# Counting edges four columns a product, and five rearrangements around it, in a graph and attention kernel

## The diff under test

- The counting one-hots have digits of 24 and 124 values instead of 48 and 62, and four columns of edges go into one product of 496 columns: 32 products a chunk. The first 16 of chunk i-1 stand ahead of the transposes of the maxima of batch i, the other 16 between the transposes and the shifted scores.
- Rounds of the owners' lists are 80 wide instead of 40; their one-hots are summed by TensorE with an identity instead of by GpSimd's tree of additions.
- The maxima of the left-overs move from attention batch 0 to the time before the shares; their one-hots are made 16 a block.
- GpSimd makes three parts of the sort key. It also waits for the edges before it gives the signal that the constants are ready.
- All four window buffers are loaded without waiting for a buffer's use.
- Expert products take 496 columns in place of 372, the bias goes in by one float32r product of 33 rows, settling products are dropped, and two of six units are ahead of the first chunk.

```diff
-    BA, BR = 40, 16
+    BA, BR = 80, 16
 # GpSimd
+            pool.wait_ge(e_in, 16)
+            nc.gpsimd.tensor_scalar(e_low, e_src, float(KS - 2), 1.0, ALU.min, ALU.add)
+            nc.gpsimd.tensor_scalar(e_sign, e_src, float(MV), -0.5, ALU.is_lt, ALU.add)
+            nc.gpsimd.tensor_scalar(e_kept, e_dst, float(MV), None, ALU.is_lt)
+            pool.drain()
+            nc.gpsimd.tensor_tensor(e_sign, e_sign, e_kept, ALU.mult).then_inc(m_ready, 1)
+            nc.gpsimd.tensor_copy(ident_b[:, :], ident[:, :])
...
-            with pool.Fori(0, n_list[0]) as i:
-                pool.wait_ge(own_oh[0], i + 1)
-                added(half_a, oho[0], BA // 2).then_inc(own_oh_used[0], 1)
...
 # ScalarE
+            for n in range(2):
+                experts(0, n)
             act.wait_ge(self_arg, 1)
             nc.scalar.activation(wself[:, :, :], wself[:, :, :], ACT.Exp)
...
 # VectorE
+            with dve.Fori(0, n_left) as i:
+                for j in range(BR // RC):
+                    V.max(m8[:, :], left)
+                    dve.drain()
+                    V.match_replace(left, m8[:, :], left, 0.0)
+                    V.tensor_copy(left_l[:, bass.ds(BR * i + RC * j, RC)], m8[:, :])
+                    dve.drain()
+            dve.wait_ge(share_ps, 1)
+            for n in range(2):
+                V.tensor_reduce((share0, share)[n][:, :], ps[:, 5 + n, 0:4 * P].rearrange("p (s o) -> p o s", s=4), AX.X, ALU.add)
...
-                    if v < DA:
-                        ins = V.tensor_scalar(oha[:, c % 2, :, v, :], halves(digit[:, 0, at]), float(v), None, ALU.is_equal)
+                    if v < U:
+                        d, oh, m = digit[:, 0, at], oha[c % 2][:, :, v, :], v
                     else:
-                        ins = V.tensor_scalar(ohb[:, c % 2, :, v - DA, :], halves(digit[:, 1, at]), float(v - DA), None, ALU.is_equal)
+                        d, oh, m = digit[:, 1, at], ohb[c % 2][:, :, v - U, :], v - U
+                    ins = V.tensor_scalar(oh, d.rearrange("p (j n) -> p j n", j=4), float(m), None, ALU.is_equal)
...
-                    with dve.Fori(0, n_left) as n:
-                        for k in range(2):
-                            left_octet(n, k)
+                    with dve.Fori(0, n_left) as n:
+                        left_block(n)
 # TensorE
+                        for s in range(0, oh.shape[1], 4):
+                            ins = mm(ps[:, 5 + n, 0:4 * P], ident_b[:, :], oh[:, s:s + 4, :].rearrange("p s o -> p (s o)"),
+                                     start=False, stop=False)
...
-            def count(c, first=0, last=HC // 2):
+            def count(c, first=0, last=HC // 4):
...
-                    ins = mm(hist, oha[:, c % 2, :, :, n].rearrange("p j v -> p (j v)"),
-                             ohb[:, c % 2, :, :, n].rearrange("p j v -> p (j v)"), start=False, stop=False)
+                    ins = mm(hist, oha[c % 2][:, :, :, n].rearrange("p j v -> p (j v)"),
+                             ohb[c % 2][:, :, :, n].rearrange("p j v -> p (j v)"), start=False, stop=False)
...
             for i in range(B):
                 scores(i)
+                if i >= 1:
+                    count(i - 1, 0, HC // 8)
                 pe.wait_ge(nm_ready, i + 1)
                 for t in range(T):
                     ins = mm(ps[0:33, 4 + t // 3, P * (t % 3):P * (t % 3) + P], nmx[:, t, :], ident[0:P, 0:P],
                              start=True, stop=True)
                 ins.then_inc(m_ps, 1)
+                if i >= 1:
+                    count(i - 1, HC // 8, HC // 4)
                 shifted_scores(i)
-                if i >= 1:
-                    count(i - 1)
...
+            pe.wait_ge(crow_in, 1)
+            for n in range(2):
+                hidden(0, n)
+                experts(0, n)
...
-                    for n in range(2 * E):
-                        if n >= 4:
-                            pe.wait_ge(hid_ev, 4 * E * i + (2 * E * k + n - 3))
-                            settle(n % 4, w1[:, n // 2, :])
...
+                    hidden(2 * i, k + 2)
                     sums(i, k)
...
-                        mm(ps[0:P, at, 0:E * C], ones[0:1, 0:P], b2_row[:, :], start=True, stop=False)
+                    mm(ps[0:P, bank, c0:c0 + E * C], ones33[:, :], b2r[:, :], start=True, stop=False)
...
+                    experts(2 * i, k + 2)
```

More of the change, by code:

```diff
@@ L81, in audio_tower @@
     BIG = 1.0e38
-    DA, DB, DP = 48, 62, 64
-    assert DA * DB == M and 2 * DB == P
+    DP = 32
     HC = 128
@@ L148, in audio_tower @@
         o0 += 3 * NW
[L149 to L154, removed]
+        oho_b = tok[:, o0:o0 + BA * P // 4].bitcast(BF16).rearrange("p (s o) -> p s o", s=BA // 2)
+        o0 += BA * P // 4
+        assert o0 <= HC * P // 2
         big = sb("big", [128, E * NW + G * E * C])
@@ L215, in audio_tower @@
         posi = sb("posi", [128, BA], I32)
[L216 to L219, removed]
+        lk = sb("lk", [128, BR])
+        lu = sb("lu", [128, BR])
+        lp = sb("lp", [128, BR])
+        ident_b = sb("ident_b", [128, 128], BF16)
         spare = ebuf[:, 1, :].bitcast(F32)
@@ L265, in audio_tower @@
         zcol = sb("zcol", [C, 1])
-        xw_all = big[:, 0:2 * T * WIN * C].rearrange("p (a t s c) -> p a t s c", a=2, s=WIN, c=C)
-        xw = xw_all[0:P]
+        XW = T * WIN * C
+        xw_all = [a.rearrange("p (t s c) -> p t s c", s=WIN, c=C)
+                  for a in (big[:, 0:XW], big[:, XW:2 * XW], tok[:, HC * P // 2 - XW:HC * P // 2], tok[:, 0:XW])]
+        xw = [a[0:P] for a in xw_all]
         PT = big[0:P, 0:T * NW].rearrange("p (t n) -> p t n", t=T)
-        HH = big[:, 0:E * NW].rearrange("p (e n) -> p e n", e=E)
+        HH = big[:, 0:E * 4 * P].rearrange("p (e n) -> p e n", e=E)
         Oe = big[0:P, E * NW:E * NW + G * E * C].rearrange("p (g e c) -> p g e c", e=E, c=C)
@@ L306, in audio_tower @@
         e_in = sem("e_in")
-        xw_in = [sem("xw_in0"), sem("xw_in1")]
-        xw_used = sem("xw_used")
+        xw_in = [sem(f"xw_in{n}") for n in range(B)]
+        m_ready = sem("m_ready")
         wT_ps = sem("wT_ps")
@@ L457, in _ @@
             load(w2[:, :, :], W2.rearrange("e f c -> f e c"))
-            load(b2_row[:, :], row(b2, E * C, 1))
+            for r in (0, 32):
+                load(b2_rows[r:r + 1, :], row(b2, E * C, 1))
             load(wsig[:, :], sig_W)
@@ L463, in _, with fetch @@
             sp.dma_start(src_table[0:1, :], empty_row[:, :]).then_inc(T_out, 16)
[L465 to L470, removed]
-                        for k in range(2):
[L472 to L487, removed]
+            def fetch(b, p0, p1, t0, t1):
+                sp.dma_start(xw_all[b][p0:p1, t0:t1].rearrange("p t s c -> p t (s c)"),
+                             bass.AP(x.tensor, (b * L + t0 * P + p0) * C, [[C, p1 - p0], [P * C, t1 - t0], [1, WIN * C]]))\
+                    .then_inc(xw_in[b], 16)
+            for b in range(2):
+                fetch(b, 0, 128, 0, T)
+            sp.wait_ge(sc_ps, 2 * WIN)
+            sp.wait_ge(share_ps, 1)
+            fetch(2, 0, 128, 0, T)
+            fetch(3, 0, 128, 0, T - 1)
+            fetch(3, 0, 112, T - 1, T)
+            fetch(3, 112, PV, T - 1, T)
+            sp.wait_ge(chunks_ready, 1)
+            n_chunks2 = sp.value_load(ni[0:1, 4:5], min_val=PAIRS + 1, max_val=NE // (2 * SC))
+            sp.wait_ge(zf_ready, 1)
+            with sp.Fori(0, n_chunks2) as i:
+                for k in range(2):
+                    sp.dma_start(routed_chunks[bass.ds(2 * i + k, 1), :, :].rearrange("a p s -> p (a s)"),
+                                 zfill[:, :]).then_inc(filled, 16)
             sp.wait_ge(routed_all, 1)
@@ L546, in _ @@
             pool.wait_ge(rounds_ready, 2)
-            n_list = [pool.value_load(ni[0:1, n:n + 1], min_val=2 - n, max_val=m) for n, m in enumerate((RA // BA, REST // BR))]
+            n_list = [pool.value_load(ni[0:1, n:n + 1], min_val=1, max_val=m) for n, m in enumerate((RA // BA, REST // BR))]
             def go():
@@ L597, in scatter @@
                                                  kint[:, j:j + 1], None).then_inc(sent, 16)
-            pool.wait_ge(pos_ready[0], 1)
-            scatter(0, slice(0, BA), BA)
-            with pool.Fori(1, n_list[0]) as i:
+            with pool.Fori(0, n_list[0]) as i:
                 pool.wait_ge(pos_ready[0], i + 1)
-                pool.wait_ge(sent, 16 * BA * i)
                 go()
-                scatter(0, bass.ds(BA * i, BA), BA)
+                scatter(bass.ds(BA * i, BA), BA)
+                pool.wait_ge(sent, 16 * BA * i + 16 * BA)
+                go()
             with pool.Fori(0, n_list[1]) as i:
                 pool.wait_ge(pos_ready[1], i + 1)
-                pool.wait_ge(sent, 16 * BA * n_list[0] + 16 * BR * i)
                 go()
[L610 to L613, removed]
+                scatter(bass.ds(RA + BR * i, BR), BR)
```

(129 more changed lines are left out.)

169 lines of the change are left out of this document (59 added, 110 removed).

## What the kernel has to compute

```python
h = _L0_tok_ref(x, ...)                        # additive attention in a window of 9
h = h + _L0_attn_ref(_layernorm(h), ...)       # softmax attention, 4 batches of 742 rows
h = h + _L0_ffn_ref(_layernorm(h), ..., edge_index)   # GAT scores of 4 experts, top 2, expert MLPs
h = h + _L1_attn_ref(_layernorm(h), q_weight)  # sigmoid attention
h = h + _L1_ffn_ref(_layernorm(h), weight, bias)      # product in logarithms
# in the third:  M = 16*1024 nodes as declared, here the 4*742 = 2968 rows of h
e = leaky_relu(a_src[src] + a_dst[dst]); ee = exp(e - segment_max(e, dst)[dst])
alpha = ee / (segment_sum(ee, dst)[dst] + 1e-16)
agg = segment_sum(h[src] * alpha, dst) + b_gat
# src and dst are 262144 random edges in 0..16383 and one self loop a node
```

## The kernel as it stood

| what | value |
| --- | --- |
| time, median of 3 | 892.59 us (889.79 to 900.54) |
| the profiled execution | 897.85 us, its span 896.1 us |
| TensorE busy | 581.1 us (65%), 2466 products |
| VectorE busy | 537.4 us (60%), 1307 instructions |
| GpSimd busy | 300.4 us (34%) |
| ScalarE busy | 171.4 us (19%) |
| granted TensorE clock from 136 to 490 us | 0.50 to 0.68 of full speed |

### Profiler output for the unedited kernel

How to read it: one execution, slowest core, us unless ns; L and a number is a source line. 1 busy time by engine, 2 the same in 40 slices (tenths; PEclk the granted TensorE clock), 3 DMA queues, 4 the chain that set the end, 5 groups by cost and what they waited for, 6 DMA issues and landing times.

```text
span 896.1 us, 7716 instructions
## 1 busy us (share of the span) xinstructions
PE 581.1 (65%) x2466; PEld 434.3 (48%) x2466; DVE 537.4 (60%) x1307; ACT 171.4 (19%) x245; POOL 300.4 (34%) x257
## 2 busy tenths in 40 slices
PE   2979500101875889899899713889998324069973
PEld 2657400001653867778687601556465211058863
DVE  5978979797388451514705318664847694941544
ACT  1212200000121020010200202041241110035654
POOL 1000563786772060000000188787786500000000
PEclk9989855555655555775655655657657566569996
DMA  4500000050000000000000010010011100000001
GB/s 132 177 3 0 1 0 3 1 156 2 1 0 1 0 2 1 0 1 1 0 1 1 12 8 6 6 6 5 5 6 4 5 0 0 0 1 1 0 1 35
DMA packets 21295, 13.12 MB, mean 15 GB/s; under 512 B 17175, under 2 KB 17556, under 8 KB 21006
## 3 DMA queue, kind: packets, MB, share of 16 engines
q1 hardware_dynamic: 14846, 9.47, 3.8%
q0 software_dynamic: 6144, 1.16, 2.7%
q10 hardware_dynamic: 272, 2.10, 0.6%
HBM read 11.47 MB, written 1.10 MB: 14 GB/s over the span
## 4 chain that ended last, share of the span: by engine, by line
PE 43%; DVE 30%; issue 10%; DVEq 4%; ACT 4%; POOLq 3%; POOL 2%; DMA 2%; SPq 0%; ACTq 0%
PE ps L1527 6%; PE ps L1594 5%; PE ps L1639 5%; DVE eroom L1269 4%; PE ps L1659 4%; PE ps L1454 4%; PE ps L1691 4%; DVE eroom L1274 3%; PE ps L1657 2%; POOL gs L617 2%; DVE room L972 2%; PE ps L1580 2%; PE ps L1584 2%; PE ps L1568 1%; DVE eroom L972 1%
## 5 line engine op out<-in xcount | busy, mean ns | idle before, releaser
L617 POOL DMA_INDIRECT gs<-src_table,sidx x96 | 154.3, 1607 | 194.1 <-DMA src_table<-tok 156.0
L596 POOL DMA_INDIRECT routed<-kint,posi x96 | 112.2, 1169 | 30.9 <-issue 30.9
L1454 PE MATMUL ps<-ident,tok 124*64 124x124 f32 (+1 forms) x168 | 28.4, 352 | 104.4 <-DVE tok L1055 87.7
L1639 PE MATMUL ps<-eroom,ident 124*124 124x480 f32 x96 | 52.9, 716 | 42.5 <-DVE eroom L1274 42.5
L1454 PEld LDWEIGHTS ps<-ident,tok 124*64 124x64 f32 (+1 forms) x168 | 27.4, 204 | 105.6 <-issue 64.1
L1594 PEld LDWEIGHTS ps<-big 124*124 124x124 f32 (+1 forms) x288 | 60.0, 326 | 3.9 <-issue 3.7
L1594 PE MATMUL ps<-big 124*124 124x65 f32 (+1 forms) x288 | 60.7, 411 | 0.6 <-issue 0.6
L1639 PEld LDWEIGHTS ps<-eroom,ident 124*124 124x124 f32 x96 | 22.4, 241 | 73.6 <-DVE eroom L1274 47.9
L1527 PE MATMUL ps<-tok,room 128*128 128x124 bf16 x256 | 54.6, 388 | 0.0
L1649 PE MATMUL ps<-tok,w 64*128 x64 | 46.6, 868 | 5.0 <-DVE wcl L1215 2.7
L1527 PEld LDWEIGHTS ps<-tok,room 128*128 128x128 bf16 x256 | 42.9, 169 | 11.3 <-issue 1.1
(11 more groups left out here) (391 smaller groups left out, 1176.0 us busy)
## 6 DMA issues: line engine op xcount, KB each, us to landing
big<-in_x_dram SPq DMA_DIRECT2D x3, 1728.0 KB, 8.6
ebuf<-in_L_ffn_edge_index_dram ACTq DMA_DIRECT2D x1, 2048.0 KB, 8.5
routed<-kint,posi POOLq DMA_INDIRECT x96
gs<-src_table,sidx POOLq DMA_INDIRECT x96, 3.0
big<-in_x_dram SPq DMA_DIRECT2D x1, 1440.0 KB
tok<-in_x_dram SPq DMA_DIRECT2D x6, 125.0 KB
out_dram<-h SPq DMA_DIRECT2D x4, 168.0 KB
w<-in_L_ffn_W_dram SPq DMA_DIRECT2D x2, 128.0 KB
```

The costliest lines, as they stand in the source:

```text
L596: nc.gpsimd.indirect_dma_start(routed, bass.IndirectOffsetOnAxis(posi[:, j:j + 1], 0), kint[:, j:j + 1], None).then_inc(sent, 16)
L617: nc.gpsimd.indirect_dma_start(gs[:, k, j, :], None, src_table, bass.IndirectOffsetOnAxis(sidx[:, k, j:j + 1], 0)).then_inc(g_in[k], 16)
L1454: return mm(out_, in_, ident[0:n, 0:n], start=True, stop=True)
L1639: ins = mm(ps[0:P, 6 + k, 0:AU], ident[0:P, 0:P], vr[:, s, :], start=(s == 0), stop=(s == SC // 2 - 1))
```

## On the chip

Slower: a run takes 9.1% more time than it did.

The changed kernel takes 974.56 us (median of 4, 972.66 to 975.77) against 891.19 us: a ratio of 1.0915, 95% interval 1.0845 to 1.0984, so 83 us slower. Its profiled execution has a span of 971.7 us. The profiled execution of the kernel before lay some 7 us above its median, so stages compared by the two traces differ by 75.6 us in all and not by 83.

The account below looks back on a forecast made before the run. TensorE's counting products were taken to set the attention stage's end. From 892.6 us, +47 for counts, -13 octets, -12 start and -8 edge stage gave 907 us, no change by 2% (chance 0.38), between 850 and 926.

Parts of the forecast that it names:

- the terms that were to pay for it: Credits against the dearer counts: about 7 hidden in attention waits, octets -13, start -12, edge stage -8 us.
- The counts, 54 us more: Attention stage: at 1.71 ns a stepped column a chunk's counts take 27.1 us, 13.5 more, 54 over four chunks.
- strongest way to faster: Counting products: the 212 ns belong to the weight load, a chunk takes 17.5 us, the whole 869; chance of faster 0.33.
- That hides about 7.: Attention: three chunks' counts fill TensorE's waits for the maxima and their row, hiding about 7 us, so +47.
- The octets, -13: Attention batch 0: octets of left-overs, 28 us, leave; about 11 us stay, 4 us of extra one-hots come: -13.
- The start, -12: Ahead of attention: VectorE's stalls of some 18 us and a second round go, octets' maxima come in: -12.
- The edge stage, -8: Edge stage: 22.2 us of bias products shorten, two expert units move ahead, first chunk delayed about 15: -8.
- slower case: Counts unhidden, first chunk's delay not won back, GpSimd's key operations stall VectorE at the start: 925 us; chance of slower 0.29.

## Review

### Why the prediction was wrong

The forecast was 907 us and no change by 2%, from 850 to 926; the kernel takes 974.56 us, 83 us more than before. The main cause is the term that was forecast: the counting products read their moving columns in steps, at 1.7 ns a column whatever the clock, and the change doubled these columns (32 products of 496 a chunk for 64 of 124). The counts took 108.5 us instead of 54.6. With half of the new columns left out, which is the old number, the kernel was 48 us faster by its median and 54 by its ratio to the kernel before. What failed are the terms that were to pay for it, 40 us in sum: with what came beside them they turned into 29 us more (83 - 54). By stages of the two traces, the softmax attention became 61 us longer where the forecast had 34 (47 - 13), the start 5 longer where it had 12 less, and the edge stage 11 longer where it had 8 less.

- **The counts, 54 us more.** Right: 53.9 measured, and TensorE is on the chain with all of it. That the step in the moving operand is the cause, and not the weight load, which was the forecast's strongest way to faster, was shown by reading the same number of columns contiguously: 29.3 us for all counts, with the weights still in steps.
- **"That hides about 7."** The forecast put half of each count ahead of the transposes of the maxima and the other half ahead of the shifted scores, to fill TensorE's waits there. The waits did go: those for the maxima and their row fell from 9.8 to 2.7 us over the four batches. The failed step is that nothing was charged for it. Stepped products ahead of them leave the granted clock at the lower level, so twelve transposes took 2.62 us instead of the 1.47 of the kernel before, and the shifted scores kept TensorE busy for 14.3 to 14.4 us in all three batches that have a count, where the kernel before had one of the three at the full clock, at 8.5. Over the stage TensorE was busy with the transposes and the shifted scores for 79.3 us instead of 66.1. These 13 us, the 54 of the counts and the 7 hidden make 60 of the stage's 61. With the whole count put back behind the shifted scores the kernel took 967.76 us, 7 less by its median, with overlapping intervals, and its attention stage was 8.8 us shorter in the trace: in the changed kernel the new order costs more than it hides.
- **The octets, -13.** The forecast took the rounds of eight maxima of left-over edges out of batch 0, 28 us of its chain, for 11 us of digits and one-hots that stay and 4 us of more counting one-hots. This gave nothing. From the first norm's transposes to the first counting one-hots it was 64.2 us and is 59.5. VectorE left the octets out but then waited 12.3 us for TensorE to use the first block of left-overs: there is one buffer for the blocks, and TensorE reaches them only behind the shifted scores. The failed step is that durations were taken off VectorE's chain without asking when its consumer would come. The one-hots behind grew from 26 to 34 us, 4 of them as forecast, so they end 4 us later than before. Whether a second buffer would bring the gain was not tried.
- **The start, -12.** The forecast moved the share sums from GpSimd to TensorE, which ends VectorE's stalls beside them, and saved two rounds for the octets that come in. The items that were counted are about right in sum: with the key made by VectorE again the first norm's transposes start 14 us earlier than in the kernel before. The failed step is that GpSimd's four new operations were named only as a risk. They take 27.6 us, and VectorE's operations were held until they ended, one of 1.23 us for 7.96; and the signal for the constants behind them let TensorE start at 38.96 us, for which VectorE waited once more. Both together cost 17.7 us of the kernel's time, some 14 of them by the later keys. The kernel before had shown a stall of this kind: 4.88 us for 40 elements beside the share sums.
- **The edge stage, -8.** The forecast set 23 us of gain, from cheaper bias products and from two expert units ahead of the chunks, against a delay of about 15. The stage became 11 us longer. The delay was sized well: with the exponentials of the self loops made ahead of these units the kernel took 15.7 us less. The failed step is the 23 us. The bias products did fall from 22.2 to 10.8 us, but without the delay the stage is only 3 us shorter than before, since the fetches of sources set the pace then: one gather of GpSimd takes 1.28 us alone and up to 3.9 us beside VectorE, and these gathers make 48.5% of the stage's chain, where they made 6.6% in the kernel before.

With contiguous reading, early exponentials and the key on VectorE together the kernel took 826.89 us, and these three gains add to within 0.3 us. The range failed because each of the four credits was taken at full price and their errors were one-sided. The forecast's slower case, 925 us, named the late exponentials' delay and GpSimd's key operations, but put 18 us on them and on unhidden counts together, where the two alone cost 15.7 and 17.7; and it had no price for the clock and for the wait for the left-over blocks.

### What to carry to other kernels

Count the moving columns that TensorE reads in steps, not its products: fewer and wider products bring nothing when the columns are what costs, and one-hots or other tables for it are best laid out so that a product's columns lie side by side. Before moving work ahead of a wait, ask what clock it leaves behind and whether the work that it overtakes runs slower. Work given to GpSimd while VectorE is on the critical path is not free: here 27.6 us of GpSimd's operations held VectorE's up by 20 us, and VectorE makes the same parts of the key itself in 6. When a loop is taken off an engine, look up when its consumer will free the buffer.

### What the runs showed of the hardware

A moving operand of bf16 read every 32nd element (64 bytes apart) cost 0.85 us for 496 columns, 1.7 ns each, and the same number contiguous 0.21 us at the full clock (15 in 3.10 us); the kernel before, with every 64th element, had the same 1.7 ns. The Trainium skill (SBUF — State Buffer, Door 1) says that each access which crosses to a new line of 16 bytes pays a penalty; the runs agree, and give it a size.

Not in the forecast: stepped products kept TensorE busy without a gap, yet the granted clock stayed at its lower level of 1.2 GHz during and after them (0.50 over 13.4 us of counts and 14.3 us of scores); with contiguous ones it was 1.00 over 3.1 and 8.3 us. Reading contiguously raised the clock of batches 1 to 3 and took 114.6 us off the kernel, though the counts themselves give back only 79. For products at full clock the Trainium skill (TensorE: Matmul & The Clock Gate, Back-to-back issue gap) gives as the isolated gap the columns divided by 2.4 GHz and 2.5 ns more, by estimate 0.21 us here, and says that a stream of loads and products does better, 131 ns at 512 columns; the trace agrees with the first, with 0.21 us, and does not show the second.
